# First attention of an eight-core kernel: the score banks of PSUM are split 3 and 2 in place of 2 and 2

**Profiler page.** The page is one execution under the profiler, slowest core; times in us unless marked ns, Lnnn a source line. Parts: engine busy times, 40 slices in busy tenths (PEclk is TensorE's granted clock), DMA queues, the critical chain, the costliest instruction groups (busy, mean ns, idle before and its releaser), DMA issues. The chain is left out here.

```text
span 3873.7 us, 53468 instructions; the slowest of 8 cores (3855.5 to 3873.7 us)
## 1 busy us (share of the span) xinstructions
PE 3201.5 (83%) x19724; PEld 1383.8 (36%) x19724; DVE 1324.3 (34%) x1894; ACT 1941.4 (50%) x2213; POOL 230.6 (6%) x223
## 2 busy tenths in 40 slices
PE   2999999999876677589999678589997579989983
PEld 1333333333222234234444235234443234445441
DVE  5332333233218451812222461722234420112435
ACT  3899999999980357111112357121123313114564
POOL 1000000000000330000000330000001110000000
PEclk9999999999998878799999887789999789999996
DMA  8000000000002300562212300562225450122016
GB/s 224 14 9 10 1 9 9 9 1 1 1 1 93 63 10 12 163 120 38 39 55 104 74 12 5 165 121 39 39 76 178 163 97 1 44 91 95 1 42 198
DMA packets 73746, 235.04 MB, mean 61 GB/s; under 512 B 10776, under 2 KB 15256, under 8 KB 71704
## 3 DMA queue, kind: packets, MB, share of 16 engines
q1 hardware_dynamic: 57976, 155.34, 12.3%
q0 software_dynamic: 15520, 76.29, 10.1%
HBM read 214.56 MB, written 76.02 MB: 75 GB/s over the span
## 5 line engine op out<-in xcount | busy, mean ns | idle before, releaser
L354 ACT ACTIVATE p_at<-p_ps_s,p_m8v 128x1024 bf16<-128x1024 f32 x1024 | 1030.6, 1311 | 2.0 <-PE p_ps_s L294 1.8
L978 PE MATMUL p_ps<-HT,p_w 128*128 128x512 bf16 (+1 forms) x2816 | 613.4, 380 | 24.0 <-DMA p_w<-f_w 24.0
L294 PE MATMUL p_ps_s<-p_qz,p_kT 64*128 64x512 bf16 x2048 | 402.0, 380 | 72.1 <-ACT p_at L354 38.0
L978 PEld LDWEIGHTS p_ps<-HT,p_w 128*128 128x128 bf16 (+1 forms) x2816 | 273.1, 97 | 363.8 <-issue 32.9
L1017 ACT ACTIVATE p_gball<-p_ps,p_b1v 128x512 bf16<-128x512 f32 (+1 forms) x176 | 120.7, 687 | 481.2 <-PE p_ps L978 481.2
L998 PE MATMUL p_ps<-p_w2sb,p_acts 128*128 128x512 bf16 (+1 forms) x1408 | 330.8, 390 | 3.7 <-DVE p_acts L1061 3.7
L1061 DVE SCALAR_TENSOR_TENSOR p_acts<-p_ps,p_b1v,p_gball 128x512 bf16<-128x512 f32 (+1 forms) x176 | 131.8, 750 | 511.5 <-ACT p_gball L1017 511.5
L294 PEld LDWEIGHTS p_ps_s<-p_qz,p_kT 64*128 64x128 bf16 x2048 | 126.5, 92 | 274.7 <-issue 274.7
L568 PE MATMUL p_ps_qk<-p_wqkv,HT 128*128 128x512 bf16 x512 | 165.1, 406 | 66.1 <-DMA p_wqkv<-f_wqkv 66.1
L279 PE MATMUL p_ps_p<-HT,p_w 128*128 128x512 bf16 x512 | 192.3, 395 | 17.9 <-DMA p_w<-l_w_qkv 14.5
L304 PE MATMUL p_ps_av<-p_at,p_vsb 128*32 128x512 bf16 x2048 | 205.0, 390 | 0.4 <-ACT p_at L354 0.4
(11 more groups left out here) (214 smaller groups left out, 3524.0 us busy)
## 6 DMA issues: line engine op xcount, KB each, us to landing
p_w<-f_w POOLq DMA_DIRECT2D x44, 512.0 KB, 5.1
p_qf<-s_xr SPq DMA_DIRECT2D x62, 256.0 KB, 4.4
s_xr<-p_sq SPq DMA_DIRECT2D x62, 256.0 KB, 2.9
p_xt<-s_xr SPq DMA_DIRECT2D x24, 512.0 KB, 4.2
p_w2sb<-f_w POOLq DMA_DIRECT2D x2, 5632.0 KB, 40.7
p_xt<-x SPq DMA_DIRECT2D x16, 512.0 KB, 4.8
s_xr<-p_xn POOLq DMA_DIRECT2D x16, 512.0 KB, 5.6
s_s<-p_otile SPq DMA_DIRECT2D x16, 512.0 KB, 2.7
```

The costliest lines, as they stand in the source:

```text
L294: m = e.matmul(ps_s[hp][:, i * 512:(i + 1) * 512], kT[b][r:r + 64, kt * 128:(kt + 1) * 128], qz[b][hp][r:r + 64, qc * 512:(qc + 1) * 512], ...
L354: e.activation(at[s % RING][:, hp * 1024:(hp + 1) * 1024], ps_s[hp][:], AF.Exp, bias=m8v[:], scale=float(32 ** -0.5)).then_inc(S["ex"], 1)
L978: m = e.matmul(ps[n % 3][0:sz, h * 512:(h + 1) * 512], wb[:, h * 1024 + k * 128:h * 1024 + k * 128 + sz], hT[k][:, tc * 512:(tc + 1) * 512 ...
```

**Timings so far.**

| what | before |
|---|---|
| time, median of 3 runs | 3874.71 us (3874.39 to 4044.02) |
| profiled execution: time, span of the slowest core | 3875.21 us, 3873.7 us |
| granted TensorE clock, mean of a core | 0.920 to 0.928 |
| window 400 to 600 us (first attention, with projections): PE, DVE, ACT busy | 193.07, 58.28, 199.71 us of 200, clock 1.00 |
| window 1000 to 1100 us (last group, no projections): PE, DVE, ACT busy | 75.47, 17.74, 99.79 us of 100, clock 1.00 |
| back-to-back matmuls of one form elsewhere (L978) | 2816 in 613.4 us busy, 0.22 us each |
| reciprocal of 128x512 on DVE (L394) | 3352 ns each |
| copy of 32x512 of a projection on DVE (L375) | 687 ns each, four for a unit of queries |

**Reference program.**

```python
def _L0_attn_ref(x, w_qkv, w_out, b_out, ln_gamma, ln_beta):
    HEADS, DIM_HEAD, EPS = 32, 32, 1e-06
    b, n, dim = x.shape
    scale = DIM_HEAD ** (-0.5)
    qkv = x @ w_qkv
    qkv = qkv.reshape(b, n, 3, HEADS, DIM_HEAD)
    qkv = jnp.transpose(qkv, (2, 0, 3, 1, 4))
    q, k, v = (qkv[0], qkv[1], qkv[2])
    dots = jnp.einsum('bhnd,bhmd->bhnm', q, k) * scale
    attn = jax.nn.softmax(dots, axis=-1)
    out = jnp.einsum('bhnm,bhmd->bhnd', attn, v)
    out = jnp.transpose(out, (0, 2, 1, 3)).reshape(b, n, HEADS * DIM_HEAD)
    out = out @ w_out + b_out
    mu = jnp.mean(out, axis=-1, keepdims=True)
    var = jnp.mean((out - mu) ** 2, axis=-1, keepdims=True)
    return (out - mu) / jnp.sqrt(var + EPS) * ln_gamma + ln_beta
```

**Modification.** The five score banks become a buffer of three banks and one of two, used in turn; one exponential covers 1536 or 1024 columns, so that five score tiles take two instructions. Number n of a score tile runs through the whole stage (4 for each step), and `tiles_of` tells which tiles an exponential covers; the scores are still issued two in a half step, with the values or sums and the projections behind each pair. The first tile of a buffer waits for the exponential before last. The ring of weights holds 35 tiles instead of 32. The projections keep one PSUM bank instead of two (the first group, ahead of the scores, borrows a score bank as its second), and their pieces are placed anew: a unit of 8 matmuls that was spread over 8 half steps one by one now takes 2, 2, 2, 1, 1 and then none in three; the units of the values, 2 in each of four half steps, now take 3, 3, 2 and none. The reciprocal is cut into four parts of 128 columns, issued in steps of their own.

```diff
@@ -212,8 +212,12 @@
     NS = HG * 64
     NIT = HG * 4
     LAG = 3
-    RING = 8
+    NU = NS * 4
+    RING = 35
     POS = (0, 2, 1, 3)
+    exp_of = lambda n: n // 5 * 2 + (n % 5 >= 3)
+    tiles_of = lambda x: range(x // 2 * 5 + (x % 2) * 3, min(x // 2 * 5 + 3 + (x % 2) * 2, NU))
+    NX = exp_of(NU - 1) + 1
     with ExitStack() as ctx:
         M = Mem(nc, ctx, pfx, ["ld", "cst", "qkm", "qke", "sc", "ex", "av", "sm", "eva", "evs", "tt", "om", "oe", "dv",
                                "var", "rt", "ot", "st0", "st1"], pool, ["wo", "w0", "w1"])
@@ -224,7 +228,7 @@
         qz = [[M.sb(f"qz{i}_{h}", [128, NTOK], BF16) for h in range(2)] for i in range(2)]
         kT = [M.sb(f"kT{i}", [128, NTOK], BF16) for i in range(2)]
         vsb = [M.sb(f"vsb{i}", [128, NTOK], BF16) for i in range(2)]
-        at = [M.sb(f"at{i}", [128, 2048], BF16) for i in range(RING)]
+        at = M.sb("at", [128, RING * 512], BF16)
         wo = M.sb("wo", [128, 8 * 1024], BF16)
         bbc, gbc, bebc = [M.sb(n, [128, D]) for n in ("bbc", "gbc", "bebc")]
         ones = M.sb("ones", [128, 32], BF16)
@@ -235,16 +239,29 @@
         rt = [M.sb(f"rt{i}", [128, 1]) for i in range(2)]
         m8v, epsv = [M.sb(n, [128, 1]) for n in ("m8v", "epsv")]
         otile = [M.sb(f"otile{i}", [128, D]) for i in range(2)]
-        ps_s = [M.ps(f"ps_s{i}", [128, 1024]) for i in range(2)]
+        ps_s = [M.ps("ps_s0", [128, 1536]), M.ps("ps_s1", [128, 1024])]
         ps_av = M.ps("ps_av", [128, 512])
         ps_sm = M.ps("ps_sm", [128, 512])
-        ps_p = [M.ps(f"ps_p{i}", [128, 512]) for i in range(2)]
+        ps_p = M.ps("ps_p", [128, 512])
+
+        def bank(g, u):
+
+            return ps_s[0][:, 0:512] if g == 0 and u % 2 else ps_p[:]
 
         def pieces(j, half):
 
-            if j < 32:
-                return range(2 * j + half, 2 * j + half + 1)
-            return range(64 + 4 * (j - 32) + 2 * half, 64 + 4 * (j - 32) + 2 * half + 2)
+            h = 2 * j + half
+            if h < 64:
+                u, k = h // 8, h % 8
+                a, n = ((0, 2), (2, 2), (4, 2), (6, 1), (7, 1), (8, 0), (8, 0), (8, 0))[k]
+            else:
+                u, k = 8 + (h - 64) // 4, h % 4
+                a, n = ((0, 3), (3, 3), (6, 2), (8, 0))[k]
+            return range(u * 8 + a, u * 8 + a + n)
+
+        def weights(n):
+
+            return at[:, n % RING * 512:(n % RING + 1) * 512]
 
         def sync(e):
             M.clear_stale(e)
@@ -274,12 +291,12 @@
                 if idx == 0:
                     e.wait_ge(S[f"w{b}"], 16 * (g // 2 + 1))
                 if c == 0 and n >= 2:
-                    e.wait_ge(S["qke"], n - 1)
+                    e.wait_ge(S["qke"], n - 1 if g == 0 else n)
                 if u < 8:
-                    m = e.matmul(ps_p[n % 2][:], w[b][:, (u // 4) * 1024 + c * 128:(u // 4) * 1024 + (c + 1) * 128],
+                    m = e.matmul(bank(g, u), w[b][:, (u // 4) * 1024 + c * 128:(u // 4) * 1024 + (c + 1) * 128],
                                  xn[c][:, (u % 4) * 512:(u % 4 + 1) * 512], start=(c == 0), stop=(c == 7))
                 else:
-                    m = e.matmul(ps_p[n % 2][:, 0:128], xn[c][:, (u - 8) * 128:(u - 7) * 128],
+                    m = e.matmul(bank(g, u)[:, 0:128], xn[c][:, (u - 8) * 128:(u - 7) * 128],
                                  w[b][:, 2048 + c * 128:2048 + (c + 1) * 128], start=(c == 0), stop=(c == 7))
                 if c == 7:
                     m.then_inc(S["qkm"], 1)
@@ -287,22 +304,25 @@
             def scores(s, hp):
                 g, qc, kt = s // 64, (s // 16) % 4, s % 16
                 b = g % 2
-                if s:
-                    e.wait_ge(S["ex"], 2 * (s - 1) + hp + 1)
                 for i in range(2):
-                    r = i * 64
-                    m = e.matmul(ps_s[hp][:, i * 512:(i + 1) * 512], kT[b][r:r + 64, kt * 128:(kt + 1) * 128],
+                    n, r = 4 * s + 2 * hp + i, i * 64
+                    x = exp_of(n)
+                    k = n - tiles_of(x)[0]
+                    if k == 0 and x >= 2:
+                        e.wait_ge(S["ex"], x - 1)
+                    m = e.matmul(ps_s[x % 2][:, k * 512:(k + 1) * 512], kT[b][r:r + 64, kt * 128:(kt + 1) * 128],
                                  qz[b][hp][r:r + 64, qc * 512:(qc + 1) * 512], start=True, stop=True, tile_position=(r, 0))
-                m.then_inc(S["sc"], 1)
+                    if n == tiles_of(x)[-1]:
+                        m.then_inc(S["sc"], 1)
 
             def values(s):
                 it, kt, b = s // 16, s % 16, (s // 64) % 2
-                e.wait_ge(S["ex"], 2 * s + 2)
+                e.wait_ge(S["ex"], exp_of(4 * s + 3) + 1)
                 if kt == 0 and it:
                     e.wait_ge(S["eva"], it)
                 for j in range(4):
                     m = e.matmul(ps_av[j * 32:j * 32 + 32, :], vsb[b][:, kt * 128 + j * 32:kt * 128 + j * 32 + 32],
-                                 at[s % RING][:, POS[j] * 512:(POS[j] + 1) * 512], start=(kt == 0), stop=(kt == 15),
+                                 weights(4 * s + POS[j]), start=(kt == 0), stop=(kt == 15),
                                  tile_position=(0, j * 32))
                 m.then_inc(S["av"], 1)
 
@@ -311,7 +331,7 @@
                 if kt == 0 and it:
                     e.wait_ge(S["evs"], it)
                 for j in range(4):
-                    m = e.matmul(ps_sm[j * 32:j * 32 + 32, :], ones[:], at[s % RING][:, POS[j] * 512:(POS[j] + 1) * 512],
+                    m = e.matmul(ps_sm[j * 32:j * 32 + 32, :], ones[:], weights(4 * s + POS[j]),
                                  start=(kt == 0), stop=(kt == 15), tile_position=(0, j * 32))
                 m.then_inc(S["sm"], 1)
 
@@ -346,13 +366,13 @@
 
         def scalar(e):
             e.wait_ge(S["cst"], 3)
-            for s in range(NS):
-                if s >= RING:
-                    e.wait_ge(S["sm"], s - RING + 1)
-                for hp in range(2):
-                    e.wait_ge(S["sc"], 2 * s + hp + 1)
-                    e.activation(at[s % RING][:, hp * 1024:(hp + 1) * 1024], ps_s[hp][:], AF.Exp,
-                                 bias=m8v[:], scale=float(32 ** -0.5)).then_inc(S["ex"], 1)
+            for x in range(NX):
+                n0, n1 = tiles_of(x)[0], tiles_of(x)[-1] + 1
+                if n1 > RING:
+                    e.wait_ge(S["sm"], (n1 - 1 - RING) // 4 + 1)
+                e.wait_ge(S["sc"], x + 1)
+                e.activation(at[:, n0 % RING * 512:(n0 % RING + n1 - n0) * 512], ps_s[x % 2][:, 0:(n1 - n0) * 512], AF.Exp,
+                             bias=m8v[:], scale=float(32 ** -0.5)).then_inc(S["ex"], 1)
             for t in range(NT):
                 e.wait_ge(S["var"], t + 1)
                 e.activation(rt[t % 2][:], mv[t % 2][:, 1:2], AF.Sqrt, bias=epsv[:]).then_inc(S["rt"], 1)
@@ -372,41 +392,52 @@
                 e.wait_ge(S["qkm"], n + 1)
                 if u < 4:
                     for h in range(4):
-                        c = e.tensor_copy(qz[b][h % 2][h * 32:h * 32 + 32, u * 512:(u + 1) * 512], ps_p[n % 2][h * 32:h * 32 + 32, :])
+                        c = e.tensor_copy(qz[b][h % 2][h * 32:h * 32 + 32, u * 512:(u + 1) * 512], bank(g, u)[h * 32:h * 32 + 32, :])
                         if h < 3:
                             dv.done(c)
                     c.then_inc(S["qke"], 1)
                     e.wait_ge(dv.sem, dv.n)
                 elif u < 8:
-                    e.tensor_copy(kT[b][:, (u - 4) * 512:(u - 3) * 512], ps_p[n % 2][:]).then_inc(S["qke"], 1)
+                    e.tensor_copy(kT[b][:, (u - 4) * 512:(u - 3) * 512], bank(g, u)).then_inc(S["qke"], 1)
                 else:
-                    e.tensor_copy(vsb[b][:, (u - 8) * 128:(u - 7) * 128], ps_p[n % 2][:, 0:128]).then_inc(S["qke"], 1)
-
-            def tail(it):
+                    e.tensor_copy(vsb[b][:, (u - 8) * 128:(u - 7) * 128], bank(g, u)[:, 0:128]).then_inc(S["qke"], 1)
+
+            def tail(it, part):
+
                 g, q0 = it // 4, (it % 4) * 512
-                e.wait_ge(S["av"], 16 * (it + 1))
-                if it:
-                    e.wait_ge(S["tt"], it)
-                e.tensor_copy(avS[:], ps_av[:]).then_inc(S["eva"], 1)
-                e.wait_ge(S["sm"], 16 * (it + 1))
-                e.tensor_copy(smS[:], ps_sm[:]).then_inc(S["evs"], 1)
-                e.wait_ge(S["evs"], it + 1)
-                dv.done(e.reciprocal(rcS[:], smS[:]))
-                e.wait_ge(dv.sem, dv.n)
-                e.tensor_tensor(oall[g][:, q0:q0 + 512], avS[:], rcS[:], ALU.mult).then_inc(S["tt"], 1)
+                if part == 0:
+                    e.wait_ge(S["av"], 16 * (it + 1))
+                    if it:
+                        e.wait_ge(S["tt"], it)
+                    e.tensor_copy(avS[:], ps_av[:]).then_inc(S["eva"], 1)
+                    e.wait_ge(S["sm"], 16 * (it + 1))
+                    e.tensor_copy(smS[:], ps_sm[:]).then_inc(S["evs"], 1)
```

(21 more changed lines are left out.)

**Forecast.** The prediction took the loop between TensorE and ScalarE around the three-bank buffer to bound the first attention: 358 x 0.47 + 51 x 0.18, about 177 us more, giving 4050 us, range 3965 to 4115.

**Outcome.** The kernel now needs 7.4% more time.

The kernel after takes 4156.87 us against 3874.55 us before; the ratio is 1.0739, with a 95% interval of 1.0718 to 1.076. It is 282 us slower. (Now and then one die of the chip runs at a lower clock for a whole execution, whatever the kernel; such executions are left out of every comparison here.)

The account below looks back on a forecast made before the run.

Parts of the forecast that it names:

- The loop between the engines: First attention: work before the three-bank buffer's last tile delays its exponential; five tiles take 2.70 or 2.99 us against 2.52.
- The hand-overs: Between TensorE's scores and ScalarE's exponentials: two hand-overs per five tiles, estimated at 0.1 us together.
- The granted clock: First attention: the prediction named no clock and no change of it, and took scores at 0.39 us.
- The sum: First attention: 358 fives at 0.47 us with projections plus 51 at 0.18 us without, about 177 us more.
- The saving of fewer exponentials: ScalarE in the first attention: 819 instructions instead of 1024, 0.13 us fixed each, save at most 27 us.
- The other half of the change: Single projection bank and split reciprocal: add or save a few microseconds at most, since VectorE is mostly idle.
- The way to a faster kernel that the prediction named: First attention: three-bank buffer still filled under the 1024-column exponential, saving stands, about 3848 us; no separate chance given.

**Why the prediction had the direction right and the size too small.**

The main cause of the 282 us is that the buffer of three banks cannot be filled in one go: the scores are still issued two in a half step, so values or sums, and projections, stand between the buffer's first and last tile, and all of them lie between the end of the exponential that frees the buffer and the start of the next one on it. ScalarE was idle 258 us before its exponentials of 1536 columns and 6 us before those of 1024. Filling each buffer in one go, with nothing else altered, took the kernel from 4156.87 to 3899.28 us and that idle time from 258 to 18.5 us. The forecast had this wait; two steps of it failed, the price of the hand-overs and, above all, the clock.

- **The loop between the engines: right.** The prediction added up, for five tiles, the exponential of 1536 columns (1.55 us forecast, 1.54 measured), a pair of scores, the work of the half step, the last scores and the hand-overs, and had ScalarE wait in every cycle. Each of these stands in the timeline of the kernel after.
- **The hand-overs: mis-sized.** From the exponential's end to the scores and from the scores to the next exponential the forecast took 0.1 us together, an estimate with no row behind it; the timeline after has 0.15 and 0.09 us. The trace of the kernel before had them already, where a row of either engine stands alone:

```profile
1018.20 0.39 PE L294 MATMUL p_ps_s<-p_qz,p_kT 64*128 64x512 bf16 x2 [0.65 <-DVE p_vsb L383]
...
1018.69 1.11 ACT L354 ACTIVATE p_at<-p_ps_s,p_m8v 128x1024 bf16<-128x1024 f32 x1 [0.21 <-PE p_ps_s L294]
...
1019.95 0.39 PE L294 MATMUL p_ps_s<-p_qz,p_kT 64*128 64x512 bf16 x2 [0.37 <-ACT p_at L354]
```

  Scores that end at 1018.59 let the exponential start at 1018.69, and its end at 1019.80 lets the next scores start at 1019.95: 0.10 and 0.15 us. With that, five tiles take 2.82 us at full clock where 2.70 was forecast without projections, and 3.06 on average where 2.99 was forecast with them; there the work between the buffer's first and last tile is shorter than forecast (0.87 us on average against 0.32 + 0.34 + 0.29) and hides half of the miss. Over 51 and 358 cycles this is 51 x 0.12 + 358 x 0.07 = 31 us.
- **The granted clock: left out.** The sum took every TensorE duration at full clock, as the stage had run at 1.00 before, and gave no reason why that should stay so. In the kernel after the granted clock was 0.94 on average with projections and 0.59 in the last group, where most stretches ran at 0.50 (1.2 GHz). The work within the buffer's fill, from its first tile to its last, then takes longer: 3.47 us for five tiles in place of 2.82. In the last group this cost 173 - 146 = 27 us: adding three matmuls whose results nobody reads to every five half steps there brought the clock back to 1.00 and the group from 173 to 146 us. In the seven groups with projections 66 cycles with a lower clock took 3.70 us against 3.06 at full clock, 66 x 0.64 = 42 us. Some of these cycles carry more projections than the average; against full-clock cycles with the same projections within the fill they are about 39 us longer. That part is read from the trace and was not tested by a run. The Trainium skill, in "TensorE: Matmul & The Clock Gate", section "What's actually happening", says that "the default state is throttled, and activity releases the throttle"; the run with the added matmuls agrees (0.59 became 1.00). Not every wait lowers the clock: in the last group of the kernel before TensorE waited 0.28 us in each half step and kept 1.00, while with the buffers filled in one go it waited 0.65 to 0.71 us in a row and the group had 0.92. Which waits lower it was not tested.
- **The sum.** Forecast 177 us; the loop as measured at full clock adds 31 us and the clock 42 + 27 = 69 us, together 277 us. That is what the stage lost from its first to its last exponential (1031.2 us became 1308.4); the other 5 us of the 282 lie outside it. The time of 4156.87 us lies above the range of 3965 to 4115 us because the range was set around a sum at full clock; it held no case in which the clock falls.
- **The saving of fewer exponentials: about right in size, and never in the time.** The forecast was at most 27 us, 0.13 us for each instruction saved. With the buffers filled in one go five tiles take 2.44 us in the last group at full clock, against 2.52 before, so 0.08 us or 3%; over 410 cycles that would be about 33 us. The kernel after never gets it. The one that fills its buffers in one go does not get it either: it takes 926 us in the groups with projections, as long as the kernel that has the other half of the change alone (923 to 929), against 903 before, and in the last group a lower clock takes the saving back (130 us against 129).
- **The other half of the change: small, but priced too low.** "A few microseconds at most" was forecast for the single projection bank and the split reciprocal. Put alone into the kernel before, with the bursts, they cost 0.44% (0.08% to 0.79%), about 17 us, and 20 to 28 us in the trace; projections wait there for the single bank while VectorE copies (0.96 us of waiting in the cycle looked at), so that VectorE was mostly idle on average was no reason for a few.

The way to a faster kernel that the prediction named, TensorE passing values and projections under the exponential of 1024 columns, did not come about: ScalarE was idle before 409 of its 410 exponentials of 1536 columns.

**What to carry to other kernels.**

When a PSUM buffer grows, look at what stands in program order between its first and its last write: with two buffers in turn, all of that lies between the exponential that frees the buffer and the next one on it, and only the other buffer's exponential covers it. So a larger buffer wants its writes moved together, or the saving of fewer, longer instructions turns into a wait several times its size. Read the hand-overs of such a loop from the trace at hand before adding it up; they were there to be read. And where a change makes TensorE wait longer in every cycle, count what a lower clock would do to the matmuls inside the new critical loop, beside the sum with their old durations.

**What the runs showed of the hardware that was not expected.**

- The granted clock fell to 0.50 in most of the last group although TensorE never rested for more than 1.1 us at a time there, and matmuls of 512 columns went from 0.39 to 0.6 us. Three more matmuls in every five half steps gave 1.00 and made this group faster by 27 us.
- An exponential of 1536 columns lasts 1541 ns when ScalarE has waited before it, and one of 1024 columns right behind it 1107 ns, with 0.10 us of overlap between the two records (2.55 us together). When neither waits, the pair takes 2.44 us, 0.2 us less than the sum of 2.65.
